# A two-layer local-attention stage on eight cores: scores moved ahead of the values' projection, half the exponentials moved ahead of ScalarE's copies

### What does this kernel compute?

```
x = x + attn(layernorm(x))                  # first stage, 16 heads of 8
x = x + ffn(layernorm(x)):                  # second stage, two layers of
    h = shift_token(x)                      # half the features from the token before
    q, k, v = split(h @ wqkv)               # 8 heads of 64
    q, k = rotary_xpos(l2norm(q) * qs, l2norm(k) * ksc)
    o = local_attention(q, k, v)            # windows of 64: own and previous window
    x = x + o @ wo
    h = layernorm(shift_token(x)) * lg + lb
    a, g = split(h @ w1 + b1)
    x = x + (a * gelu(g)) @ w2 + b2
```

### What was edited?

In slot 2 and in the odd slots from 3 to 15, TensorE issues `scores` of the item ahead of `project_v`. In slot 2 and in the odd slots from 3 to 13, ScalarE takes the first four of the item's eight exponentials ahead of the copy of the values (`v_over`) and of the transposed output (`o_over`); the other four stay where all eight were. In the odd slots from 3 to 15, VectorE runs `tile_normalise` ahead of the sums of squares (`norms`). The even slots from 4 on are as before, and no instruction is added or removed.

```
@@ TensorE
+                scores_first = now is not None and second is None and s > 1
+                if scores_first:
+                    scores(now)
                 if now is not None:
                     project_v(now, s)
                 if second is not None:
                     last_chunk(second)
                 attention(0)
-                if now is not None:
+                if now is not None and not scores_first:
                     scores(now)
                 if before is not None:
                     turn_o(before, s)
@@ VectorE
                 attention(1)
+                tokens_first = older is not None and GATES_AT.get(s) is not None
+                if tokens_first:
+                    tile_normalise(older)
                 if second_next is not None:
                     norms(second_next)
                 if second_next is not None and second_next < EARLY:
                     rotate_by_cos(second_next)
-                if older is not None:
+                if older is not None and not tokens_first:
                     tile_normalise(older)
@@ ScalarE
-            def exps(m):
-                for h in range(H2):
+            def exps(m, heads):
+                for h in heads:
...
-                ins.then_inc(exp_ready, 1)
+                if heads[-1] == H2 - 1:
+                    ins.then_inc(exp_ready, 1)
...
                 if second_next is not None:
                     squares(second_next)
+                early = range(PAIR2 if now is not None and second is None and 1 < s < LAST_SLOT - 1 else 0)
+                if early:
+                    exps(now, early)
                 if now is not None:
                     v_over(now)
...
                 if before is not None and now != ITEMS - 1:
                     o_over(before)
                 if now is not None:
-                    exps(now)
+                    exps(now, range(len(early), H2))
```

### What did one profiled run look like?

The page is one execution under the profiler, slowest core; times in us unless marked ns, Lnnn a source line. Parts: engine busy times, 40 slices in busy tenths (PEclk is TensorE's granted clock), DMA queues, the critical chain, the costliest instruction groups (busy, mean ns, idle before and its releaser), DMA issues.

```text
span 313.0 us, 7197 instructions; the slowest of 8 cores (310.4 to 313.0 us)
## 1 busy us (share of the span) xinstructions
PE 278.6 (89%) x2498; PEld 174.3 (56%) x2498; DVE 230.7 (74%) x852; ACT 224.2 (72%) x450; POOL 189.3 (60%) x213
## 2 busy tenths in 40 slices
PE   8999879999996879978989989989989989979886
PEld 3455333343443325665656666666667666757675
DVE  7698986889884557797777677677676776775745
ACT  7432265677755979686789599599699699589561
POOL 6526132674346899849868668669669669670010
PEclk9996598999999999999999999999999999999999
DMA  6336574554302000011011011011011011101201
GB/s 157 130 116 150 152 167 97 169 141 130 98 13 93 4 0 19 18 36 41 21 24 34 25 41 34 7 38 36 9 36 38 13 32 38 46 15 38 54 3 34
DMA packets 15155, 18.35 MB, mean 59 GB/s; under 512 B 4853, under 2 KB 10755, under 8 KB 15119
## 3 DMA queue, kind: packets, MB, share of 16 engines
q1 hardware_dynamic: 14703, 17.70, 21.5%
q10 hardware_dynamic: 416, 0.20, 0.2%
HBM read 10.97 MB, written 2.10 MB: 42 GB/s over the span
## 4 chain that ended last, share of the span: by engine, by line
PE 40%; ACT 21%; DVE 18%; issue 10%; POOL 5%; SPq 3%; DMA 2%; ACTq 0%; POOLq 0%; DVEq 0%
PE ps L477 6%; ACT PX L1341 6%; DVE ps L970 5%; PE ps L649 5%; PE ps L591 4%; PE ps L706 3%; DVE PX L1032 3%; PE ps L774 3%; PE ps L664 3%; ACT L1233 2%; PE ps L684 2%; PE ps L542 2%; ACT RAW L1331 2%; PE ps L539 2%; ACT G L1391 2%
## 5 line engine op out<-in xcount | busy, mean ns | idle before, releaser
L970 DVE CUSTOM_DVE_ANT_0 ps<-ps,causal 128x512 f32<-128x512 f32 (+3 forms) x128 | 59.2, 521 | 11.7 <-PE ps L542 10.4
L1584 POOL TENSOR_TENSOR inv<-ss,nhalf 128x16 f32<-128x16 f32 x16 | 46.9, 2929 | 1.3
L1600 POOL TENSOR_TENSOR RS<-RAW,rot 128x512 f32<-128x512 f32 x32 | 41.2, 1291 | 1.7 <-ACT RAW L1331 1.7
L1341 ACT ACTIVATE PX<-PX,nm 128x128 f32<-128x128 f32 x128 | 39.2, 392 | 0.8 <-DVE nm L1032 0.8
L563 PE MATMUL ps<-QA,KA 128*128 128x512 bf16 (+3 forms) x128 | 33.1, 313 | 3.2 <-DMA QA<-NMT 1.7
L542 PE MATMUL ps<-KA,QA 96*128 96x512 bf16 (+1 forms) x112 | 31.2, 336 | 3.9 <-DVE nmax L970 3.4
L1295 ACT ACTIVATE opened<-ps 128x512 f32<-128x512 f32 (+1 forms) x48 | 23.2, 535 | 13.6 <-PE ps L563 13.3
L1032 DVE CUSTOM_DVE_ANT_0 PX<-ps,band 128x128 f32<-128x128 f32 x128 | 28.2, 285 | 5.3 <-PE ps L684 5.2
L649 PE MATMUL ps<-wqkv,ZT 128*128 128x512 f32 x64 | 30.8, 603 | 0.9 <-ACT ZT L1306 0.9
L1295 ACT ACTIVATE PT<-ps 128x512 f32<-128x512 f32 (+1 forms) x48 | 22.9, 543 | 10.9 <-PE ps L563 10.6
L1331 ACT COPY RAW<-ps 128x1024 f32<-128x1024 f32 x16 | 16.2, 1013 | 16.4 <-PE ps L649 16.4
(11 more groups left out here) (162 smaller groups left out, 699.7 us busy)
## 6 DMA issues: line engine op xcount, KB each, us to landing
V_even<-V_odd SPq DMA_DIRECT2D x32, 130.0 KB, 2.3
QA<-parts SPq DMA_DIRECT2D x24, 96.0 KB
KA<-parts SPq DMA_DIRECT2D x24, 96.0 KB
wqkv<-in_wqkv SPq DMA_DIRECT2D x2, 768.0 KB, 4.3
parts<-opened SPq DMA_DIRECT2D x2, 384.0 KB, 2.6
parts<-opened SPq DMA_DIRECT2D x6, 128.0 KB
w<-in_w SPq DMA_DIRECT2D x1, 682.0 KB
RS<-in_head_rope SPq DMA_DIRECT2D x1, 512.0 KB, 4.6
```

The costliest lines, as they stand in the source:

```text
L970: ins = v.tensor_tensor_reduce(for_max(x)[:, c0:c0 + w], for_max(x)[:, c0:c0 + w], causal[:, S - w:S], -1.0, -NEG, ALU.add, ALU.min, nmax[ ...
L1341: ins = a.activation(PX[:, h * P:(h + 1) * P], PX[:, h * P:(h + 1) * P], ACT.Exp, bias=nm[:, h:h + 1], scale=-1.0)
L1584: g.tensor_tensor(inv[m % 2][:, :], ss[:, :], nhalf[:, :], ALU.pow).then_inc(inv_ready, 1)
L1600: ins = g.tensor_tensor(turned[:, w, :, :, :], by_half[:, w, :, :, :], table[:, w, :, :].unsqueeze(1).to_broadcast([P, H2, 2, E2 // 2]), A ...
```

### What were the times without the change?

| | |
|---|---|
| median of 3 runs | 315.38 us (313.8 to 316.15) |
| profiled execution | 314.75 us, span 313.0 us on its slowest core |
| busy share of the span | PE 89%, DVE 74%, ACT 72%, POOL 60% |
| chain that ended last, by engine | PE 40%, ACT 21%, DVE 18%, issue 10%, POOL 5% |
| granted TensorE clock, mean | 0.967 to 0.978 by core |

### What did the forecast say?

The odd slot's path, from attend through half_turn and ScalarE's copies and gates, was taken as the bound. Five slots' 2.3 us and slot 15's 0.5 us made about 2.7 us on 315.4: 318.0 us, 8 in 10 between 314.8 and 319.8.

### What happened to the run time?

The edit cost 1.4% of the run time.

The kernel became slower: a median of 320.33 us against 315.51 us, the ratio of the runs 1.0141 (95% interval 1.0104 to 1.0178), about 4.4 us. The profiled execution took 321.44 us, the spans of its cores 313.9 to 319.7 us.

The account below looks back on a forecast made before the run.

Parts of the forecast that it names:

- The maxima were to begin 0.85 us sooner: Odd slots: with scores ahead of the 1.06 us values' projection, VectorE's maxima begin about 0.85 us sooner.
- The values' copy holds the bank: Odd slots: copy ends at 227.0 instead of 225.66, output projection at 229.6; each slot loses about 0.45 us.
- The tokens normalised first were to gain on VectorE: Tokens normalised ahead of the sums of squares gain more on VectorE than the maxima's 0.85 us, without reaching the end.
- Slots 2 and 13 were to be nearly balanced: Slots 2 and 13: gains and losses nearly cancel.
- Slot 15 was to lose 0.5 us: Slot 15: values' copy stays first but waits for a later projection, as does the output behind it; 0.5 us estimated.
- The gain that was held possible, down to 310 us: Values' copy soon enough, exponentials end earlier: seven slots gain up to 0.85 us each; faster by over 1% given 0.08.

### Why the time rose, and by more than forecast

**The cause.** The change costs 4.33 us on a core with an undisturbed clock, for two reasons, each of which alone makes the kernel slower. First, the values' copy on ScalarE was put behind four exponentials (in slot 15 behind a later projection); the projected values occupy the PSUM bank that the transposed output needs next, so TensorE waits for the copy, 12.8 us over the execution, and output projection and turned tokens follow late. Second, normalising the tokens ahead of the sums of squares makes VectorE wait about 1 us for GpSimd's root and then stand behind GpSimd's rotation, so that sums, inverse root and normalised queries all come late.

Normalising the tokens first, added alone to the kernel before, measured 1.0111 (1.0029 to 1.0193) and lost 2.96 us on an undisturbed core. The changed kernel with that move taken back measured 1.0151 (1.0093 to 1.021), no better than the changed kernel; on an undisturbed core it lost 2.67 us instead of 4.33, but seven of its eight profiled cores had stretches of slow clock. With that move kept and the values in another bank it measured 1.0123 (1.0057 to 1.0189), a loss of 3.57 us. With both undone it measured 1.0047 (1.0006 to 1.0089), a loss of 0.56 us, and on an undisturbed core all slots but the last were back at their old length.

**The maxima were to begin 0.85 us sooner.** Right. Counted from the start of the product with the values they began 0.94 us sooner in the middle odd slots (2.37 us instead of 3.31), and their wait for the scores fell from 5.2 to 0.9 us in all.

**The values' copy holds the bank, so the turned tokens (`half_turn`) were to come about 0.45 us late in every odd slot.** The mechanism was right: the chain after runs from the values' copy through the output's transposes and projection to the turned tokens, and copy and projection ended 1.33 us late, as forecast (1.34). The size was too high. The turned tokens do not wait for the end of the projection as it was taken from the trace: in the odd slot that was compared they start at 204.10 us and the projection's busy time ends at 204.26. Counted from VectorE's write of the output they start after 5.25 us instead of 4.96, so 0.29 us late. With the tokens put back, so that the bank is the only cause, a pair of slots (an odd one and the even one beside it) lost 0.24 us (23.54 against 23.31 on average). That the changed kernel lost 0.41 us per pair, near 0.45, is luck: the other move, which alone lost 0.38 us, added the rest. The two do not add up in full, since they overlap.

**The tokens normalised first were to gain on VectorE.** This step failed, and with it the total. It looked at VectorE's order only. The root that the tokens wait for comes from GpSimd, which does it between the two halves of its rotation; by then VectorE has been idle for 1.03 us, and GpSimd is 0.11 us into the second half. The first token instruction takes 1.26 us instead of 0.31 and ends with the rotation. Before, the sums of squares filled just this time. Put behind, they start 2.4 us after the maxima; the inverse root then meets VectorE's addition (1.21 us, started 0.04 us earlier) and takes 3.95 us instead of 2.93. What was taken for a gain that does not reach the end, and so entered the total at nothing, costs 1.66 us on top of the held bank (4.33 us with this move, 2.67 without it), and 2.96 us alone.

The Trainium skill, SBUF — State Buffer, section "Who interferes with whom", says that GpSimd shares one pair of ports with VectorE, that a VectorE instruction in a two-port mode contends for it, or one with two inputs in SBUF if the GpSimd instruction reads SBUF, and that whichever issues first holds it for its whole instruction while the other blocks. The trace agrees where the later one waits: the token instruction began 0.11 us after the rotation and ended 0.05 us after its end (0.05 us also in the kernel with both undone), and the inverse root that began 0.04 us after the addition took 1.02 us more. It does not agree the other way round: in the kernel before the inverse root began first (229.10 us, 2.93 us long), and the addition that began at 229.46 us still took 1.21 us. The measurement decides: here an inverse root that began first did not hold up the addition.

**Slots 2 and 13 were to be nearly balanced.** Wrong for both. Slots 13 and 14 lost 1.16 us. There the chain after runs through GpSimd's inverse root and the normalised queries, where in the middle slots it runs through ScalarE's gates and copies. The queries start at 281.09 us, 9.7 us after the first maxima of slot 13, where before it was 6.9 us (276.63 after 269.7), and the output of slot 13 stands behind them in VectorE's order. With the tokens put back these two slots lost only 0.27 us. Slots 2 to 4 lost 0.71 us, and none of it with the values in another bank: in slot 2 TensorE waits 2.69 us for the copy, and the copy of that slot's transposed probabilities starts 0.87 us later.

**Slot 15 was to lose 0.5 us.** Right in kind: 0.76 us measured, 0.75 us with the scores' move alone. On core 4 the copy starts when the later projection ends, and the output follows:

```profile
291.99 1.13 PE L664 MATMUL ps<-wqkv,ZT 128*128 128x512 f32 x2
293.16 0.59 ACT L1383 COPY V_odd<-ps 128x512 f32<-128x512 f32 x1 [3.50 <-PE ps L664]
...
293.89 0.63 PE L477 MATMUL ps<-ident,ON 128*128 128x128 f32 x4 [0.77 <-ACT V_odd L1383]
294.55 0.59 ACT L1370 COPY OT<-ps 128x512 f32<-128x512 f32 x1 [0.51 <-PE ps L477]
```

With the values in another bank and the tokens put back 0.58 us of it remain. In that kernel the copy of the values and the first exponential still stand ahead of the output's copy in ScalarE's order; that this is the reason was not tried apart.

**The sum.** About 2.7 us were forecast, 4.33 us came on an undisturbed core. Without the tokens' move the loss is 2.67 us, just the forecast, but that agreement is luck too, since the terms are shared out otherwise: 1.65 us in slots 2 to 12 where five slots of 0.45 us (2.3 us) were forecast, 0.27 us in slots 13 and 14 where it was almost nothing, 0.75 us in slot 15 where it was 0.5. The tokens' move adds the other 1.66 us, 0.76 of it in slots 5 to 12 and 0.89 in slots 13 and 14. The direction was right; the range ended at 319.8 us, below the measured 320.33. The 4.33 us on top of the 315.4 us before would make 319.7; how much of the rest is stretches of slow clock and how much scatter between runs was not separated.

**The gain that was held possible, down to 310 us.** It would not have come even without the two costs. With both undone the maxima still begin 0.94 us earlier, and a pair takes 23.3 us as before: in the trace the turned tokens wait for normalised tokens that end with GpSimd's rotation, which no move made earlier. In the kernel before, in the slot that the forecast was worked out on, the output projection ended at 228.26 us, the sums of squares at 228.64 and the rotation at 228.80, and the turned tokens started at 229.14: shortening one of three parallel ways gains nothing.

### What carries over to other kernels?

Before moving work ahead on an engine, list who waits for what it now delays, and which shared buffer the delayed piece still holds: here a 0.59 us copy behind 1.28 us of exponentials stopped another engine's chain. A piece moved ahead gains only if its own inputs are there; look at when the other engine delivers them, and what that engine runs at that moment. Where several chains end within a few tenths of a us of each other, shortening one gains nothing until the others are shortened too.

### What did the hardware show beyond this?

The granted clock of TensorE fell in the second stage on some cores. In the profiled execution after, cores 0, 6 and 7 show a stretch near slot 2 and one near slot 13; that of the kernel before shows none there. Core 0, busy time in each us (columns: window, length, then busy us of PE, PEld, DVE, ACT and POOL, granted clock, DMA share, GB/s):

```profile
146.00:147.00 1.00, 0.00 (x0) 0.00 (x0) 1.00 (x11) 1.00 (x5) 1.00 (x2) 1.00 0.03 8
147.00:148.00 1.00, 0.30 (x3) 0.33 (x4) 1.00 (x5) 0.56 (x2) 1.00 (x3) 1.00 0.00 0
148.00:149.00 1.00, 1.00 (x10) 1.00 (x9) 1.00 (x2) 0.64 (x2) 1.00 (x2) 0.89 0.25 60
149.00:150.00 1.00, 1.00 (x7) 1.00 (x6) 0.55 (x2) 1.00 (x4) 0.92 (x3) 0.50 0.84 191
...
152.00:153.00 1.00, 1.00 (x7) 0.76 (x6) 0.96 (x2) 0.35 (x1) 0.50 (x1) 0.90 0.01 2
```

TensorE stood idle for 2.68 us until 147.70, waiting for the values' copy; about 1 us into the work behind it the clock fell to 0.50, that is 1.2 GHz, until about 152.2 us. Core 4 had the same idle time (2.69 us) and kept the full clock, so the idle time alone does not decide it. On core 0 slots 2 to 4 took 40.04 us instead of core 4's 39.00, slots 13 and 14 24.77 instead of 23.75: about 1 us each, on top of the 4.33 us. In the kernel before with only the early exponentials added, where TensorE waits 2.43 us in the odd slots, all eight cores had such stretches.

Undoing both causes did not end this. With the tokens put back and the values in another bank, TensorE waits 1.76 us in slot 2 for VectorE to free that bank. Core 1 then shows the clock at 0.50, and five of the eight cores took 39.0 us for slots 2 to 4; core 0, with the same wait, kept the full clock and took 38.3.
